# One program instead of three: setup and experts inside the attention program, the last batch's gates among the experts of batch 0

### What is the reference?

```
x = x + attention0(layernorm(x))        # 16 heads of 8, causal, W_qkv and W_out
x = x + circulant(layernorm(x)) + bias  # FFT, a sparse complex matrix, inverse FFT: one real 128x128 matrix
x = x + attention1(layernorm(x))        # 16 heads of 8, causal, one 8x8 Wq, Wk, Wv for all heads, Wu, bu
x = x + experts(layernorm(x))
# experts, for each token:
logits = gelu(x @ wg1 + bg1) @ wg2      # 8 experts
gates  = softmax(logits), the two largest kept
y      = sum over e of gates[e] * (gelu(x @ w_in[e]) @ w_out[e])   # 128 -> 256 -> 128, all 8 computed
```

### What was edited?

`setup` and `experts` are gone as blocks; their work stands in the one program.

Head: SyncE loads batch 0 of x first, then the constants and W_qkv, sets the semaphores, loads the other weights and the other three batches of x. TensorE turns W_qkv first (`first_weights`, ScalarE copies it out), and makes the other weight forms after `v1` of batch 0 is projected (`further_weights`, with VectorE between). VectorE casts its constants after the first norm. `stats` and `rstd` of batch 1 are moved ahead of batch 0's transposes, those of batch 2 ahead of batch 1's. The k half of the first stores, and the lower half of group 0's row loads, are issued by ScalarE.

Order: `LINES` is written anew at the front and in places further on. Line 0 now holds all of batch 1's turns and projections up to `v0` ahead of the first score (before, the first scores stood between them), and lines 1 to 3 the projections of batches 2 and 3 in another spacing. In the rest the steps of a batch stand at other places between the units.

Seam: the last batch's `turn`, `gate` and `logits` leave the order. Batch 0 of the experts is written out, and these steps stand there at experts 3, 4 and 5, in the bank pairs of the experts, read by ScalarE. The gates are made in two parts: batches 0 to 2 ahead of the first combination, batch 3 after the combinations of batch 0. Exp of the first part stands behind the Gelus of experts 0 and 1, that of the second ahead of the Gelu of batch 1's first expert. The loop runs over batches 1 and 2.

The diff, cut to its core:

```diff
...
-    "xxxxxxxxxxxxxxxxxxxxwwwxxxxxxrrxxxrxxrxxrxxrxxrxxxxxxxrrrrrrrrrrrrrHrrr",
...
+    "xxxxxxxxxxxxxxxxxxxxxxwwwxxxxxxxxxxxxxxxxxrxxxxxxxrrrrrrrrrrrrrrrrrrrHrrr",
...
+    if (layer, b) == (0, 0):
+        steps[4:4] = normalisation(0, 1)[:2]
+    elif layer == 0 and b < 3:
+        steps = steps[2:]
+        if b == 1:
+            steps[2:2] = normalisation(0, 2)[:2]
...
-    last = mixing(1, B - 1)
-    hidden = [[("gate", b, 0), ("gate", b, 1)] for b in range(B)]
-    logits = [("logits", b) for b in range(B)]
-    steps += hidden[0] + last[:7] + [logits[0]] + hidden[1] + [logits[1]] + hidden[2] + last[7:]
-    steps += [logits[2]] + hidden[3] + [logits[3]]
+    last = mixing(1, B - 1)[:-2]
+    hidden = [[("gate", b, 0), ("gate", b, 1)] for b in range(B - 1)]
+    logits = [("logits", b) for b in range(B - 1)]
+    steps += hidden[0] + last + [logits[0]] + hidden[1] + [logits[1]] + hidden[2] + [logits[2]]
...
+LATE_TURN, LATE_GATE, LATE_LOGITS = 3, 4, 5
+LATE = B - 1
+LATE_STEPS = {LATE_TURN: 2, LATE_GATE: 4, LATE_LOGITS: 5}
...
+def first_stores(m, engine, which, heads, done):
+    dest = (m.q_dram, m.k_dram)[which][0].rearrange("h r d (b t) -> r b h d t", b=B)
+    for part in range(PARTS):
+        engine.dma_start(dest[part, 0, heads], m.parts[heads.start * DH:heads.stop * DH, which, part, :]).then_inc(done, 16)
...
+            x = dram["L0_attn_x"].rearrange("b (t p) d -> p (b t) d", p=P)
+            sp.dma_start(m.x[:, 0:TT, :], x[:, 0:TT, :]).then_inc(m.x_first, 16)
+            sp.dma_start(m.const[:, :], dram["consts"]).then_inc(m.loaded, 16)
+            sp.dma_start(m.raw[:, 0:3, :], dram["L0_attn_W_qkv"].rearrange("(n o) c -> o n c", o=P)).then_inc(m.loaded, 16)
+            for semaphore in sems + m.later:
+                sp.sem_inc(semaphore, 1)
+            for n, name in ((3, "L0_attn_W_out"), (4, "L1_attn_Wu"), (5, "L0_ffn_w_freq_real"), (6, "L0_ffn_w_freq_imag")):
+                sp.dma_start(m.raw[:, n, :], dram[name]).then_inc(m.raw_loaded, 16)
+            sp.dma_start(m.x[:, TT:NT, :], x[:, TT:NT, :]).then_inc(m.x_rest, 16)
...
+                        if which == 0:
+                            sp.wait_ge(cast_made, past(3))
+                            sp.wait_ge(rest_made, past(3))
+                            first_stores(m, sp, 0, slice(0, GH), first_stored)
+                        continue
...
                     if n == 0:
-                        for which, dram_parts in enumerate((m.q_dram[0], m.k_dram[0])):
-                            dest = dram_parts.rearrange("h r d (b t) -> r b h d t", b=B)
-                            for part in range(PARTS):
-                                sp.dma_start(dest[part, 0, GH:HEADS], m.parts[GH * DH:P, which, part, :]).then_inc(stored, 16)
+                        sp.wait_ge(m.own, 5)
+                        load_rows(m, sp, 0, rows_loaded, (0,))
+                        first_stores(m, sp, 0, slice(GH, HEADS), stored)
+                    else:
+                        load_rows(m, sp, n, rows_loaded)
...
+            with sp.Fori(0, B) as b:
+                sp.wait_ge(mixed, past(E * b + E))
+                sp.dma_start(out.rearrange("b (t p) d -> b p t d", p=P)[b],
+                             m.x[:, :, :].rearrange("p (b t) d -> p b t d", b=B)[:, b]).then_inc(out_stored, 16)
+            sp.wait_ge(out_stored, past(16 * B))
...
+            def first_weights():
+                pe.wait_ge(m.loaded, 2 * 16)
+                for n in range(3):
+                    done = nc.tensor.transpose(m.psum[:, OUT_BANK, n * P:(n + 1) * P], m.raw[:, n, :], ident)
+                done.then_inc(m.made, 1)
...
+            def further_weights():
+                cos, sin, nsin = (m.const[:, c:c + P] for c in (C_COS, C_SIN, C_NSIN))
+                real, imag = m.raw[:, 5, :], m.raw[:, 6, :]
+                pe.wait_ge(m.repeated, 3)
+                pe.wait_ge(m.raw_loaded, 4 * 16)
...
+                        pe.wait_ge(m.used, 1)
                     project(item)
+                    if item[1:] == (0, 0, 2, 1):
+                        further_weights()
                 elif kind == "mix":
                     layer, b = item[1:]
...
+            def pair_of(e):
+                pe.wait_ge(mixed, past(e - 1))
+                return 4 + 2 * (e % 2)
...
+            pe.wait_ge(bank_read, past(len(UNIT_AT_ORDER)))
...
+            for j in range(HJ):
+                hidden_half(0, 0, j)
+            for e in range(E):
+                if e == LATE_TURN:
+                    pe.wait_ge(normalised, past(2 * at_norm(3, LATE) + 2))
+                    bank = pair_of(e)
+                    for half in (0, 1):
+                        for t in range(4):
+                            done = nc.tensor.transpose(m.psum[:, bank + half, t * P:(t + 1) * P], m.xn[:, 4 * half + t, :], ident)
+                        done.then_inc(late_filled, 1)
+                elif e == LATE_GATE:
+                    pe.wait_ge(late_read, past(2))
+                    bank = pair_of(e)
+                    for half in (0, 1):
+                        nc.tensor.matmul(m.psum[0:G, bank + half, :], m.wg1[:, :], m.xn_t_all[:, LATE, half * BANK:(half + 1) * BANK],
+                                         start=True, stop=True).then_inc(late_filled, 1)
+                elif e == LATE_LOGITS:
+                    pe.wait_ge(late_read, past(4))
+                    bank = pair_of(e)
+                    for t in range(TT):
+                        done = nc.tensor.matmul(m.psum[:, bank, t * E:(t + 1) * E], m.gate_g[:, t * P:(t + 1) * P], m.wg2[:, :],
+                                                start=True, stop=True)
+                    done.then_inc(late_filled, 1)
+                hidden(0, e + 1)
+                if e in LATE_STEPS:
+                    pe.wait_ge(late_read, past(LATE_STEPS[e]))
+                if e > 1:
+                    pe.wait_ge(mixed, past(e - 1))
+                expert(0, e)
...
+                elif item == ("store", 0, 0, 1):
+                    act.wait_ge(cast_made, past(4))
+                    act.wait_ge(rest_made, past(4))
+                    first_stores(m, act, 1, slice(0, GH), first_stored)
+                elif item == ("rows", 0):
+                    act.wait_ge(first_stored, past(STORES))
+                    act.wait_ge(m.own, 5)
+                    load_rows(m, act, 0, rows_loaded, (1,))
+                    first_stores(m, act, 1, slice(GH, HEADS), stored)
...
+                act.wait_ge(logits_moved, past(turn + 1))
+                cols = slice(first * TT * E, last * TT * E)
+                nc.scalar.activation(m.gate[:, 1, cols], m.gate[:, 0, cols], ACT.Exp).then_inc(gate_exp, 1)
+            act.wait_ge(values_done, past(NB * GROUPS_ALL))
+            gelu(0, 0)
+            for e in range(E):
+                bank = 4 + 2 * (e % 2)
...
+                elif e == LATE_LOGITS:
+                    act.wait_ge(late_filled, past(5))
+                    nc.scalar.activation(m.logits[:, LATE * TT * E:B * TT * E], m.psum[:, bank, 0:TT * E], ACT.Copy).then_inc(late_read, 1)
+                elif e == E - 1:
+                    exponentials(LATE, B, 1)
+                if e > 0:
+                    act.wait_ge(expert_made, past(e))
+                gelu(0, e + 1)
+                if e == 0:
+                    exponentials(0, LATE, 0)
...
+            def constants_cast():
+                dve.wait_ge(m.loaded, 2 * 16)
+                nc.vector.tensor_copy(m.ident_bf[:, :], ident).then_inc(m.cast, 1)
+                nc.vector.tensor_copy(m.mask[:, :, :].rearrange("p a b -> p (a b)"), m.const[:, C_MASK:C_HEAD]).then_inc(m.cast, 1)
+                dve.wait_ge(m.head_loaded, 3 * 16)
+                for n in range(3):
+                    nc.vector.tensor_copy(m.w8r[:, n, :, :], m.w8[:, n, :].unsqueeze(1).broadcast_to([DH, HEADS, DH])).then_inc(m.repeated, 1)
...
+            dve.wait_ge(values_done, past(NB * GROUPS_ALL))
+            dve.wait_ge(bank_read, past(len(UNIT_AT_ORDER)))
+            move_logits(0, LATE, 0)
+            pick_gates(0, LATE, 0, 1)
+            dve.wait_ge(gates_made, past(1))
+            for e in range(E):
+                if e > 0:
+                    dve.wait_ge(mixed, past(e))
+                combine(0, e)
+                if e == LATE_LOGITS:
+                    dve.wait_ge(late_read, past(5))
+                    move_logits(LATE, B, 9)
+            pick_gates(LATE, B, 1, 10)
+            dve.wait_ge(gates_made, past(2))
+            with dve.Fori(1, B) as b:
...
```

More of the change, by code:

```diff
@@ new lines, in expert @@
+            def expert(b, e):
+                bank = 4 + 2 * (e % 2)
+                pe.wait_ge(gelu_done, past(GELUS * b + HJ * (e + 1)))
+                for t in range(TT):
+                    for j in range(HJ):
+                        done = nc.tensor.matmul(m.psum[:, bank + t // 4, (t % 4) * P:(t % 4 + 1) * P],
```

(44 more changed lines are left out.)

367 lines of the change are left out of this document (172 added, 195 removed).

### What did one profiled run look like?

One profiled execution on the slowest core, in us unless ns is written; L12 is line 12 of the kernel. 1 busy time (PEld: TensorE's weight loads), 2 busy tenths in 40 slices (PEclk: granted clock), 3 DMA queues, 4 the chain that ended last, 5 costly groups with the idle time before them and its releaser, 6 DMA issues. The chain is left out here.

```text
span 1219.2 us, 26837 instructions
## 1 busy us (share of the span) xinstructions
PE 1132.4 (93%) x9927; PEld 542.5 (44%) x9927; DVE 901.7 (74%) x1461; ACT 770.1 (63%) x1397; POOL 401.4 (33%) x667
## 2 busy tenths in 40 slices
PE   3479999999999999999999999999999799999997
PEld 2224343444344344433444344433342357777776
DVE  4698889998998999898899998898892253223223
ACT  1327678777888778787777787777777542322322
POOL 3143452555226462555356452142252000000000
PEclk9669999999999999899999999999998989999999
DMA  3230420112111011002111210011100000000000
GB/s 108 94 115 28 123 79 29 28 28 73 53 29 35 28 54 53 28 29 66 53 37 34 79 29 28 27 34 47 30 3 2 1 1 1 17 0 17 0 18 18
DMA packets 35336, 47.35 MB, mean 39 GB/s; under 512 B 8848, under 2 KB 15120, under 8 KB 35216
## 3 DMA queue, kind: packets, MB, share of 16 engines
q1 hardware_dynamic: 34640, 45.61, 13.1%
q10 hardware_dynamic: 576, 0.15, 0.1%
HBM read 30.53 MB, written 14.68 MB: 37 GB/s over the span
## 5 line engine op out<-in xcount | busy, mean ns | idle before, releaser
L748 ACT ACTIVATE probs<-psum 128x512 f32<-128x512 f32 x1152 | 614.3, 604 | 199.8 <-PE psum L634 197.6
L930 DVE TENSOR_REDUCE block_max<-psum 128x8 f32<-128x1024 f32 x576 | 672.3, 1218 | 70.4 <-PE psum L602 67.0
L634 PE MATMUL psum<-q_rows,k_rows 50*128 50x512 bf16 (+3 forms) x1536 | 325.1, 330 | 14.4 <-ACT probs L748 10.9
L657 PE MATMUL psum<-probs,vg 128*32 128x512 f32 (+3 forms) x3072 | 329.0, 504 | 7.4 <-POOL probs L857 4.4
L857 POOL TENSOR_SCALAR_AFFINE_SELECT probs<-probs 128x512 f32<-128x512 f32 (+1 forms) x320 | 173.9, 547 | 448.0 <-ACT probs L748 444.4
L602 PE MATMUL psum<-k_rows,q_rows 48*128 48x128 bf16 (+2 forms) x2560 | 261.4, 266 | 27.8 <-DMA k_rows<-k_split 17.7
L602 PEld LDWEIGHTS psum<-k_rows,q_rows 48*128 48x128 bf16 x2560 | 114.7, 95 | 180.6 <-DVE block_max L930 74.9
L634 PEld LDWEIGHTS psum<-q_rows,k_rows 50*128 50x128 bf16 x1536 | 105.1, 94 | 166.0 <-ACT probs L748 124.0
L1162 DVE SCALAR_TENSOR_TENSOR x<-psum,probs,x 128x128 f32 x256 | 69.1, 343 | 144.4 <-PE psum L1080 144.0
L1102 ACT ACTIVATE probs<-psum 128x1024 f32<-128x1024 f32 x64 | 65.5, 1024 | 151.5 <-PE psum L1067 151.5
L1080 PEld LDWEIGHTS psum<-w_out,probs 128*128 128x128 f32 x1024 | 119.2, 192 | 14.8 <-issue 12.9
(11 more groups left out here) (107 smaller groups left out, 617.4 us busy)
## 6 DMA issues: line engine op xcount, KB each, us to landing
k_rows<-k_split SPq DMA_DIRECT2D x384, 32.0 KB
q_rows<-q_split SPq DMA_DIRECT2D x64, 96.0 KB
q_split<-parts SPq DMA_DIRECT2D x21, 256.0 KB
k_split<-parts SPq DMA_DIRECT2D x21, 256.0 KB
q_rows<-q_split SPq DMA_DIRECT2D x64, 64.0 KB
q_rows<-q_split SPq DMA_DIRECT2D x64, 32.0 KB
out<-x SPq DMA_DIRECT2D x4, 512.0 KB, 3.2
q_rows<-shift_t SPq DMA_DIRECT2D x64, 8.0 KB
```

Source lines behind the costliest of these rows:

```text
L634: done = nc.tensor.matmul(m.psum[:, bank, col:col + w], m.k_rows[rows_of(e, True), buf, pair, kb * P:(kb + 1) * P], m.q_rows[rows_of(e, Tr ...
L657: done = nc.tensor.matmul(m.psum[32 * hh:32 * hh + 32, OUT_BANK, q0 % BANK:q0 % BANK + w], m.vg[:, n % 2, kb, hh, :], m.probs[:, (n * len( ...
L748: nc.scalar.activation(out, m.psum[rows, UNIT_AT[number % UNIT_DEPTH], 0:columns], function, **more).then_inc(bank_read, 1)
L930: nc.vector.tensor_reduce(out, blocks, axis=AX.X, op=ALU.max).then_inc(ring_read, 1)
```

### How long did it take before?

| | us |
|---|---|
| three runs | 1218.82, 1220.77, 1221.80 (median 1220.77) |
| the profiled execution | 1220.89 |
| its span | 1219.2 |
| TensorE busy | 1132.4 (93%) |
| VectorE busy | 901.7 (74%) |
| ScalarE busy | 770.1 (63%) |
| GpSimd busy | 401.4 (33%) |

### What was expected?

TensorE was taken to bound the body, leaving gains where it idles, in the head and at the seam. 1220.9 − 10.0 (head) − 1.0 (body) + 0.0 (seam) = 1209.9, so 1210 us, range 1204 to 1216.

### What happened to the run time?

New time over old: 0.9909, so faster.

The changed kernel takes 1208.67 us in the median of 13 runs (1202.62 to 1213.46), the kernel before 1218.82 beside it: a ratio of 0.9909 over all runs of both, with a 95% interval of 0.9890 to 0.9928 (the quotient of the two medians is 0.9917). In a second set of runs it was 1208.88 against 1220.61 (0.9899, 0.9880 to 0.9917). The forecast was 1210, from 1204 to 1216. The profiled execution took 1210.59, with a span of 1208.9 where before had 1219.2.

A forecast was written before the change was run, and what follows sets the result against it.

The forecast's parts named there:

- Head, −10.0: Start up to the first group's maxima: earlier x and two queues end these at 65.9 instead of 75.86 us.
- the one on batch 1's projections: Head, TensorE: second turn waits for ScalarE's read of v0 at 37.3; projections at lower clock, first score at 44.7.
- Body, −1.0: Units between head and seam: batch 2's statistics, 5.48 us of VectorE, leave the first group; counted 1, bounds 0 and 5.5.
- the bounds of ±4: Body: newly written plan lines not recurring word for word counted as 0, bounds −4 and +4 us.
- Seam, 0.0: Between attention and experts, and on to the end: −6.4 + 4.7 + 1.3 + 0.4 = 0.0 us.
- The wait of 1.31: Seam: expert 2 of batch 0 waits for combination 0, whose gates come later; +1.3 us, bounds 0 and 3.
- the inserted steps: Seam: last batch's turns, logits and gate put back between experts 3 to 5; +4.7 us, all on the path.
- the +0.4 of SyncE's waits: Seam: seven old semaphore waits of SyncE now come after the last store; +0.4 us.
- The earlier experts, −6.4: Seam: with last turns, gate and logits moved away, TensorE reaches the experts at 980.5 instead of 986.93; −6.4 us.
- the late first score: Rival, head: ScalarE's DMAs cost twice and projections stay at lower clock; head gives 4 us, total 1216; chance 0.15.
- the greater relief: Rival, body and head: VectorE's relief counts whole, −4.5 more, and head gives 1.5 more; total 1204; chance 0.16.
- the stalling new line: Rival, body: 18 newly ordered lines stall; at 0.9 us more each the time is 1226; chance 0.04.

The follow-up runs named there:

- e3: Changed kernel with all of group 0's row loads and six late stores back on SyncE, k's first store still on ScalarE: 1204.88 us, 0.9883 of before.
- e11: Changed kernel with x in one DMA behind the weights, and group 0's row loads and late stores on SyncE: 1211.69 us in one run.
- e8: Changed kernel with x loaded in one DMA behind the weights, all statistics waiting for it: 1214.33 us, 0.9940 of before.
- e7: Changed kernel with the first 512 KB of x sent behind the weights, still as its own DMA: 1208.92 us, 0.9918 of before.
- e1: Changed kernel with the loads of w_in and w_out issued one group later, behind group 5's rows: 1206.22 us, 0.9879 of before.
- e9: e1's kernel with batch 2's statistics and root meant to go behind the first shift, but they slid ahead of it: 1212.38 us, 0.9945 of before.
- e5: Changed kernel with the old seam (last batch's turns, gate, logits ahead of the experts) and Exp ahead of the first Gelu: 1203.47 us, 0.9859 of before.
- e2: Changed kernel with Exp of the first three batches ahead of expert 0's Gelu: 1203.91 us, 0.9869 of before.
- after_again: The changed kernel itself, unedited, run and traced a second time: 1208.88 us, 0.9899 of before.

### Why the prediction came out right, step by step

**Head, −10.0; measured −7.25.** The steps up to the split were right within 0.4 us: statistics, the held instruction, the split (22.24 for 22.6). Those on ScalarE's queue came 0.8 late: the loads issued by 35.25 (for 34.4), `v` read at 38.09 (for 37.3). The step that failed is the one on batch 1's projections: I let the second turn start when ScalarE begins to read `v`, and it starts at 38.83, 0.74 after that (with the late read, 1.5); from it to the first score it took 8.00 us where I had 7.35, as the lower clock lasted longer (0.50 from 28 to 44 us, 0.88 from 44 to 48); and from there to the first shift 23.87 for 23.3. The bounds of that step covered it. What the step never asked was what the second queue costs as a whole: undone, it gives back 5.2 to 5.8 us (e3, e11), so the change's head holds a loss that I had priced into the sum without seeing that it could be left out. And the gain came mostly from the division of x (7.0 us, e8 against e7), less from its early landing (1.7, after against e7). From before over e11, e8 and e7 to after, shift 0 moves by −3.8, +5.2, −7.0 and −1.7, which makes up the −7.3.

**Body, −1.0; measured +0.7 in the profiled execution.** Two errors of opposite sign. With the collision removed (e1), shift 0 to shift 31 takes 837.90 us against 845.20 before, with 8111 matmuls in either trace. Some 3 of these 7.3 us are clock, by an estimate from windows of 4 us (before has 0.50, 0.67, 0.79 and 0.79 at 496 to 504 and 572 to 580, e1 has 0.57 at 352 to 356). About 4 are left where I had 1, so the term was too small. Whether they come from the relief of VectorE or from the new plan is not shown, as e9 failed to test it. The marks in between can't tell either: from shift 0 to shift 1 it is 28.45 us against 34.44, but TensorE's busy time there is 25.20 against 31.97, since the shift now stands earlier among the units. Against this gain stands the collision in the second line, which I hadn't foreseen: 2.4 us of waiting, or 6.4 with the lower clock. The shift of group 23, which I had put near 699, came at 707.02. For the rewritten lines the bounds of ±4 held: from shift 3 to shift 31 before takes 752.25, after 750.20, and the others 747.2 to 754.4.

**Seam, 0.0; measured −3.7 in the profiled execution.** The wait of 1.31 was right, and the inserted steps nearly so: the experts start 7.01 us apart in after, but 7.99, 9.03 and 9.08 where the steps stand, 5.1 more for 4.7, and 8.48 at the wait. For the +0.4 of SyncE's waits no run shows anything: steps and wait make up the +6.6 from the first `expert` to the end within 0.1. The earlier experts, −6.4, were read from rows at two clocks: one group of gate matmuls of the kernel before ran at about half clock inside that stretch. In e5, where it doesn't, it is −5.2, and the seam as the change has it costs 1.4, which is the late Exp (e2). That the end nevertheless lies 3.7 nearer to shift 31 than before is the clock in the profiled execution of before: it has 0.59 and 0.56 from 932 to 940 besides the gate matmuls, and takes 5.1 us more than the same seam in e5; after_again, which has a stretch at 0.50 there, takes 296.06, as before does. Only one execution of before was traced. Whether its other ones, at mean clocks of 0.969 to 0.972, all have these 5 us is not shown.

So −11 was forecast and −10.3 came, by −7.3, +0.7 and −3.7. The sum was right by luck in part, because errors cancelled: a head 2.7 short, a collision and a shorter body that nearly balance, and some 5 us of clock at the seam that stand in one profile and not in the other. Of the rivals the late first score was half there (46.83), the body without the collision was shorter by about what the greater relief says, its cause being open, and the stalling new line was one line.

**What stays open.** The granted clock falls in some executions at places where the instructions, and the short waits between them, are the same as in others. Such a stretch cost 4 us behind shift 17 and again behind shift 31 in after_again, and neither is there in e1. By the mean clocks such stretches can account for the 11 us between executions of one kernel: 0.979 less 0.968, of some 1206 us, is 13 us. This is an estimate. All four runs of e5 had a mean clock of 0.976 to 0.978 (1201.4 to 1205.1 us); whether the new seam brings it on or four runs are few was not settled.

### What carries over to other kernels?

Before a DMA issue is moved to a second queue, look at what the engine of that queue does next: here 12 issues on ScalarE, with the wait for the stores ahead of them, saved some 3 us on SyncE and held the only reader of three PSUM banks for 8.6. When a plan is written anew, check each small transfer on the path against the large loads of its neighbourhood, since the order that was free of collisions before says nothing about the new one. And compare stage by stage between fixed marks, at the same granted clock: a difference of medians of 5 us had 1.4 us of mechanism in it.

### What did the runs show that I had not expected?

A transfer of 8 KB took 4.14 us instead of 1.95 behind 2 MB that had been issued 5.4 to 6.0 us earlier, and landed 0.4 after the second of them. Four of VectorE's instructions of 128x8 elements, 0.17 us each by themselves, were held to the end of the GpSimd instruction that was running, copy or arithmetic, and took 0.99 to 1.98 us (e9), while the statistics and a maximum beside the same work kept their length. And TensorE's clock, around 540 us in two executions with the same instructions and the same wait of 1.4 us ahead of shift 17. In after_again it fell right behind that wait (the shift, then windows as above):

```profile
538.53 0.22 PE L552 MATMUL psum<-ident_bf,shift 128*64 128x128 bf16 x1 [1.45 <-DVE shift L1079]
...
534.00:538.00 4.00, 3.08 (x32) 1.45 (x28) 3.93 (x4) 2.85 (x6) 3.87 (x4) 1.00 0.01 2
538.00:542.00 4.00, 3.47 (x23) 0.88 (x23) 2.92 (x7) 1.46 (x3) 0.12 (x1) 0.62 0.05 13
542.00:546.00 4.00, 4.00 (x23) 1.30 (x19) 1.94 (x3) 2.06 (x4) 0.00 (x0) 0.50 0.83 233
```

In e1 it didn't, though TensorE had not been busier just before (6.56 us of the 8 in its first two windows, 6.55 in after_again's):

```profile
536.16 0.22 PE L552 MATMUL psum<-ident_bf,shift 128*64 128x128 bf16 x1 [1.44 <-DVE shift L1079]
...
532.00:536.00 4.00, 2.72 (x22) 1.11 (x18) 3.90 (x6) 2.74 (x6) 3.63 (x3) 1.00 0.01 2
536.00:540.00 4.00, 3.84 (x34) 1.54 (x34) 3.33 (x7) 2.19 (x4) 0.00 (x0) 1.00 0.14 29
540.00:544.00 4.00, 4.00 (x40) 1.33 (x40) 3.87 (x4) 3.42 (x8) 0.00 (x0) 1.00 0.85 218
```
